# A feed-forward of eight experts recast in 22 full chunks, with the gate applied before the down product, in a two-layer perceiver kernel

## The chip, the cores and the metric

The kernel runs on one core of a Trainium2 chip. The core has four computing engines that run their own instruction streams and meet only at semaphores: TensorE (PE, with PEld for its weight loads), VectorE (DVE), ScalarE (ACT) and GpSimd (POOL). SyncE (SP) issues DMAs. Matmuls write to PSUM, eight banks of 512 fp32 columns on 128 partitions; VectorE and ScalarE read it. The metric is the device time of one execution in microseconds (us).

## The reference, cut to what matters

The model has two layers on 1024 tokens (32 by 32) of width 128. Each layer has a cross attention, an attention and an expert stage, each on a layernormed copy of x, its result added to x. The change touches three of the six.

```python
# layer 0, differential attention (8 heads of 2x128), sequences of 32 tokens
attn = softmax(A1) - lam * softmax(A2);  O = attn @ V     # then RMS norm per head, @ Wo
# layer 0, feed-forward: 8 experts, 2 chosen per token by gates, HID = 352
for e in range(E):
    gu = normed @ gate_up_weight[e].T                     # 704 rows: gate 352, up 352
    hidden = silu(gu[..., :352]) * gu[..., 352:]
    moe_out = moe_out + combine[..., e, None] * (hidden @ down_weight[e].T)
x = x + (normed_input + clip(residual_alpha, -0.5, 2.0) * moe_out)
# layer 1, expert attention: 8 experts, each an attention of 16 heads of 8, gated
for each expert:  out = out + (softmax(q k) v @ ow.T + ob) * g[..., None]
```

## The kernel before, in words

Everything is fp32 and x stays in SBUF, transposed (`S.xT`, features by tokens), for the whole program. A stage is a Python function that writes one stream per engine; the order in a stream is written out by hand, and semaphores set the meeting points. Tokens go in two halves of 512 (`HALF`) or eight tiles of 128 (`NT`).

**Differential attention, `diff_stage`.** Eight tiles, software-pipelined. PE's order in one turn is: `y` of tile n-4 (L884), `o` of n-3 (L868), `score` of n-1 (L850), `z` of n-2 (L860), `r` of n (L839). In `z` the attention of a tile stands transposed in `at`, 128 keys by 8 heads by 128 queries. Of each head's 128x128 block only the four 32x32 blocks on the diagonal are not zero, since a sequence has 32 tokens. Two matmuls of 128 rows by 512 columns cover four heads each, into `z_ps` and `y_ps[0]`. ScalarE copies the first (L906), VectorE the second (L973). VectorE's order in a turn is the softmax of the score (L947 to L958), the `z` copy (L973), then the copies of `r` (L943).

**Feed-forward, `ffn_stage`.** After a norm (block `f2n`), a loop over the eight experts. An expert's 352 hidden rows are three chunks of 128, 128 and 96. For each half and chunk (a unit, six per expert, 48 in all) PE makes a gate product (L1185) and an up product (L1186) of 512 columns, ScalarE takes the silu (L1206), VectorE multiplies by the up product into `hid` (L1227). Then PE makes 24 down products (L1194) of 128 columns, token tile by token tile, with `hid` as the stationary operand, and VectorE adds them, scaled by the token's gate, to `acc` (L1237). Gates are a number per token there, on the partitions. The choice of the two experts (`top_two`, 19 small VectorE operations in two parts, `firsts` and `seconds`, after `shifts`) runs behind the first expert's units. At the end `acc` is transposed on PE in a block of its own (L1265), scaled and added to x in two VectorE steps a half (L1275, L1278), and the norm `n3` follows. Weights come per expert, by SP; ScalarE issues the loads of `yT` and `ytm` for the next stage.

**Expert attention, the last stage (names `e5d_`).** 64 tiles of 128 tokens, one expert per four. PE's order in turn n is: scores of tile n (L2030, `s_ps`), transpose of the output of n-3 (L2039), a projection for a later expert or the output product (`project` L1966, L1869, L1972, `add_output` L1998), the attention product of n-2 (L2063, `o_ps`), and four transposes of the probabilities of n-1 (L2077, `t_ps`). ScalarE copies `t_ps` to `pt` (L2123), then the output transpose to `ot` (L2129), then saves the projection, then takes the exponential (L2139). VectorE: maximum (L2155), subtraction (L2159), reciprocal (L2174), scaling (L2179), copies of values (L1849). The output transpose is written to the first 128 columns of `t_ps`, so PE waits ahead of it until the `pt` copy has read that bank.

## Time and profile before

| | |
|---|---|
| runs, us | 795.92, 796.24, 791.14; median 795.92 |
| profiled execution, us | 795.41, its span 793.6 |
| PE busy | 678.6 us (86%) |
| VectorE, ScalarE, GpSimd busy | 457.9 (58%), 356.2 (45%), 121.3 us (15%) |
| differential attention, its tile loop | 160.6 to 269.5 us of the span |
| feed-forward, first gate product to the norm's end | 293.8 to 434.3 us |
| expert attention, its tiles | 581.0 to 790 us |
| granted clock, mean | 0.926 |

The profiled execution is 1.8 us longer than its span, and 0.5 us under the median. Busy time says which engine has most to do, not which one is waited for; that is read from what ended each idle time, which the timeline shows in brackets.

### The profile page before, as it was taken

What the parts mean: (1) busy time and instruction counts of PE and PEld (TensorE: products, weight loads), DVE (VectorE), ACT (ScalarE), POOL (GpSimd) and SP (SyncE); (2) the same over time, 40 slices, a digit from 0 to 9 for tenths busy, and PEclk for the clock granted to TensorE, in tenths of its full rate; (3) what the DMA queues carried; (4) which work ended last, traced back from release to release, by engine and by line L of the source; (5) the groups of instructions that cost most, each with busy time, mean ns of one, the idle gap of its engine ahead of it and who ended that gap; (6) DMA issues with size and microseconds to landing.
All of it is one profiled execution on the core that took longest, in us unless ns stands there. A gap on an engine that the chain in (4) does not pass through costs nothing. (4 is left out here: it accounts for less than half of the span.)

```text
span 793.6 us, 16914 instructions
## 1 busy us (share of the span) xinstructions
PE 678.6 (86%) x6445; PEld 413.4 (52%) x6445; DVE 457.9 (58%) x1173; ACT 356.2 (45%) x846; POOL 121.3 (15%) x230
## 2 busy tenths in 40 slices
PE   4779998879998869999997786497879999999986
PEld 1346664567866635566554442395345554545542
DVE  3978954355655226334344424854486878878883
ACT  4557874325565443221222225203455665656552
POOL 0223331011222100000000000380021212212210
PEclk9868999899999979999999658899998999999997
DMA  7920000000000069301100000002000000001000
GB/s 245 286 94 1 3 1 2 0 1 1 1 1 1 0 161 207 87 28 33 51 0 0 1 1 2 0 1 107 1 22 19 18 29 24 22 29 35 24 17 15
DMA packets 8893, 31.18 MB, mean 39 GB/s; under 512 B 2545, under 2 KB 4721, under 8 KB 8049
## 3 DMA queue, kind: packets, MB, share of 16 engines
q1 hardware_dynamic: 8592, 23.40, 9.3%
q10 hardware_dynamic: 226, 6.77, 3.9%
q8 instruction: 49, 0.80, 0.4%
q14 instruction: 26, 0.21, 0.1%
HBM read 25.70 MB, written 0.52 MB: 33 GB/s over the span
## 5 line engine op out<-in xcount | busy, mean ns | idle before, releaser
L1206 ACT ACTIVATE f2b_sil<-f2b_g_ps 128x512 f32<-128x512 f32 (+1 forms) x48 | 28.6, 596 | 94.5 <-PE f2b_u_ps L1186 94.5
L1849 POOL COPY vblk<-e5d_v 32x128 f32<-32x128 f32 x128 | 37.0, 289 | 196.8 <-ACT e5d_v L2104 143.7
L1227 DVE TENSOR_TENSOR f2b_hid<-f2b_sil,f2b_u_ps 128x512 f32<-128x512 f32 (+1 forms) x48 | 32.8, 686 | 53.8 <-ACT f2b_sil L1206 53.8
L1185 PE MATMUL f2b_g_ps<-f_xr,f_gu_w 128*128 128x512 f32 (+1 forms) x96 | 50.2, 604 | 1.1 <-DVE f2b_hid L1227 1.1
L1186 PE MATMUL f2b_u_ps<-f_xr,f_gu_w 128*128 128x512 f32 (+1 forms) x96 | 49.7, 600 | 0.0
L2155 DVE TENSOR_REDUCE e5d_nmax<-e5d_s_ps 128x16 f32<-128x512 f32 x64 | 44.2, 691 | 7.3 <-PE e5d_s_ps L2030 4.7
L1643 POOL TENSOR_TENSOR r4b_m<-r4b_bt,const 128x512 f32<-128x512 f32 x8 | 10.8, 1375 | 239.0 <-DVE r4b_bt L1671 239.0
L1194 PEld LDWEIGHTS f2b_d_ps<-f_down_w,f2b_hid 128*128 128x128 f32 (+1 forms) x384 | 44.1, 191 | 4.0 <-issue 4.0
L2139 ACT ACTIVATE e5d_p<-e5d_p 128x512 f32<-128x512 f32 x64 | 40.2, 628 | 13.3 <-DVE e5d_p L2159 13.3
L2159 DVE TENSOR_TENSOR e5d_p<-e5d_s_ps,e5d_nmax 128x512 f32<-128x512 f32 x64 | 44.3, 691 | 2.2
L1194 PE MATMUL f2b_d_ps<-f_down_w,f2b_hid 128*128 128x128 f32 (+1 forms) x384 | 44.2, 274 | 0.0
L2030 PE MATMUL e5d_s_ps<-kblk,e5d_qt 64*32 64x256 f32 x1024 | 42.9, 392 | 1.2 <-DVE e5d_t_p L1088 1.2
L2077 PE MATMUL e5d_t_o_ps<-const,e5d_p 128*128 128x128 f32 x256 | 42.3, 288 | 0.2
L2063 PEld LDWEIGHTS e5d_t_o_ps<-vblk,e5d_pt 128*32 128x32 f32 x2048 | 22.8, 112 | 36.4 <-issue 31.8
L2123 ACT COPY e5d_pt<-e5d_t_o_ps 128x512 f32<-128x512 f32 x64 | 37.0, 578 | 10.2 <-PE e5d_t_o_ps L2077 10.2
L2039 PE MATMUL e5d_t_o_ps<-const,e5d_on 128*128 128x128 f32 x64 | 19.4, 304 | 20.6 <-ACT e5d_pt L2123 16.9
L2039 PEld LDWEIGHTS e5d_t_o_ps<-const,e5d_on 128*128 128x128 f32 x64 | 8.9, 139 | 49.1 <-DVE e5d_on L2179 48.3
L839 PEld LDWEIGHTS d1b_r_ps<-xn,d_wkq 128*128 128x128 f32 x256 | 30.7, 191 | 6.9 <-issue 4.8
L839 PE MATMUL d1b_r_ps<-xn,d_wkq 128*128 128x128 f32 x256 | 32.3, 281 | 1.9 <-PEq L733 1.0
L2174 DVE RECIPROCAL e5d_rsum<-e5d_t_o_ps 128x16 f32<-128x16 f32 x64 | 16.4, 257 | 28.4 <-PE e5d_t_o_ps L2063 28.3
L868 PE MATMUL d1b_o_ps<-wd,d1b_z 128*128 128x256 f32 x128 | 31.1, 386 | 1.7 <-ACT d1b_junk L923 1.6
L2129 ACT COPY e5d_ot<-e5d_t_o_ps 128x128 f32<-128x128 f32 x64 | 17.0, 265 | 33.9 <-PE e5d_t_o_ps L2039 33.9
(413 smaller groups left out, 1458.8 us busy)
## 6 DMA issues: line engine op xcount, KB each, us to landing
wd<-in_wd SPq DMA_DIRECT2D x1, 5120.0 KB, 35.6
kblk<-e5d_kt SPq DMA_DIRECT2D x120, 32.0 KB, 1.9
ytm<-in_y_tm ACTq DMA_DIRECT2D x1, 3492.0 KB, 34.3
yT<-in_y_t ACTq DMA_DIRECT2D x1, 3084.0 KB
f_gu_w<-in_gate_up SPq DMA_DIRECT2D x8, 352.0 KB, 3.0
ytm<-in_y_tm SPq DMA_DIRECT2D x1, 2619.0 KB, 24.2
w<-in_qkvo SPq DMA_DIRECT2D x1, 2060.0 KB, 8.0
f_down_w<-in_down SPq DMA_DIRECT2D x8, 192.0 KB, 3.0
```

The costliest lines, as they stand in the source:

```text
L839: mm = nc.tensor.matmul(r_ps[g % 2][:, j * 128:(j + 1) * 128], wkq[:, 4 * g + j, :], S.xn[:, t * 128:(t + 1) * 128], start=True, stop=True)
L1185: nc.tensor.matmul(g_ps[u % 2][0:m, :], gu_w[:, k, c * 128:c * 128 + m], x, start=True, stop=True)
L1186: nc.tensor.matmul(u_ps[u % 2][0:m, :], gu_w[:, k, HID + c * 128:HID + c * 128 + m], x, start=True, stop=True).then_inc(gu_ready, 1)
L1194: mm = nc.tensor.matmul(d_ps[h][:, j * 128:(j + 1) * 128], hid[0:m, h, c, j * 128:(j + 1) * 128], down_w[0:m, k, c * 128:(c + 1) * 128], s ...
L1227: nc.vector.tensor_tensor(hid[0:m, h, c, :], sil[0:m, u % 2, :], u_ps[u % 2][0:m, :], ALU.mult).then_inc(hid_ready, 1)
L1849: return engine(to, v_sb[b * NQ:(b + 1) * NQ, u % 2, :, j * NQ:(j + 1) * NQ] .rearrange("p t (g d) -> p t g d", g=4))
L2030: mm = nc.tensor.matmul(s_ps[n % 2][b * NQ:(b + 1) * NQ, s, 0:HALF // 2], qt[rows, u % 2, at:at + NQ], S.kblk[rows, u % 2, :, at:at + NQ], ...
L2077: mm = nc.tensor.transpose(t_ps[:, g * 128:(g + 1) * 128], p[:, t % 2, 4 * g:4 * g + 4, :].rearrange("p h k -> p (h k)"), C("ident"))
L2123: nc.scalar.copy(pt[:, t % 2, :, :].rearrange("p g q -> p (g q)"), t_ps[:, :]).then_inc(pt_saved, 1)
L2139: nc.scalar.activation(p[:, n % 2, :, :], p[:, n % 2, :, :], ACT.Exp, scale=DHS ** -0.5).then_inc(e_ready, 1)
L2155: nc.vector.tensor_reduce(both, scores(n), AX.X, ALU.max).then_inc(max_ready, 1)
L2159: nc.vector.tensor_tensor(by_pair(p, n), scores(n), both.unsqueeze(3).to_broadcast([128, 2, HS // 2, NQ]), ALU.subtract).then_inc(sub_read ...
```

## The change

**Differential attention.** `at` holds 64 columns per head: an upper pair of sequences (partitions 0 to 63) and a lower pair (64 to 127) lie over the same columns. The two `z` matmuls take 64 rows each and 512 columns, one for each pair. The copies out write 64 columns of every head in place of 512 in a row.

**Feed-forward.** The 8 times 352 hidden rows are taken as one row of 2816, 22 full chunks of 128 across the experts' borders, so 44 units. The gates are transposed on PE to experts by tokens (L1197 of the new file), written to DRAM and read back by GpSimd's queue over all 128 partitions, 512 KB an expert, four experts held (`gate_bc`). VectorE multiplies `hid` by them in place, eight units behind; a chunk that crosses a border is two or three instructions of fewer rows. The down product then is one matmul of 512 columns a unit, with the weights stationary, and all 22 chunks add up in one PSUM bank a half. The result has its features on the partitions, so the transposes, `acc` and its additions go. GpSimd adds `S.xn` to `S.xT` early. The norm `n3` runs in the same block. The loop is unrolled, all weights have their own place, and SP issues the `yT` and `ytm` loads, behind the weights. `firsts` come ahead of the first `hid`, `seconds` behind the second.

**Expert attention.** The output transpose goes to columns 256 to 383 of `o_ps`. PE no longer waits there for the `pt` copy; the attention product waits for the copy of the last output (`ot_saved`).

```diff
@@ diff_stage
-        at = sb("at", [128, 2, HD * 128])
+        at = sb("at", [128, 2, HD * 2 * NQ])
...
+            of_pair = lambda t, g: z_sb[:, t % 2, :].rearrange("p (h q) -> p h q", h=HD)[:, :, 64 * g:64 * g + 64]
...
-                                nc.tensor.matmul(z_ps[g][:, :], xtm[:, t, :], at[:, t % 2, g * HALF:(g + 1) * HALF],
+                                rows = slice(64 * g, 64 * g + 64)
+                                nc.tensor.matmul(z_ps[g][:, :], xtm[rows, t, :], at[rows, t % 2, :],
                                                  start=True, stop=True).then_inc(z_ready, 1)
...
@@ ffn_stage, tensor
+                for n in range(UNITS + DOWN_LAG):
+                    if n < UNITS:
...
+                        if n >= 2:
+                            pe.wait_ge(hid_ready, n - 1)
+                        nc.tensor.matmul(g_ps[:, n % 2, :], w[:, c // 2, at:at + 128], half(xr, h), start=True, stop=True)
+                        nc.tensor.matmul(u_ps[:, n % 2, :], w[:, c // 2, at + 128:at + 256], half(xr, h),
+                                         start=True, stop=True).then_inc(gu_ready, 1)
+                    if n == TURN_AT:
+                        pe.wait_ge(gates_ready, 1)
...
+                    if n >= DOWN_LAG:
...
+                        pe.wait_ge(gated, GATED[m + 1])
+                        nc.tensor.matmul(y_ps[:, h, :], w[:, c // 2, at:at + 128], hid[:, m % RING, :],
+                                         start=(c == 0), stop=(c == CHUNKS - 1)).then_inc(y_ready, 1)
@@ ffn_stage, sync and gpsimd
+                sp.wait_ge(bc_in[HELD - 1], 16)
+                for n in range(FIRST, PAIRS):
+                    sp.dma_start(w[:, n, :], dram["ffn"][n, :, :]).then_inc(w_in[n], 16)
+                sp.dma_start(S.yT[0:DC, :], dram["y_t"][0:DC, :]).then_inc(S.yt_in, 16)
...
+                def broadcast(e):
+                    pool.dma_start(gate_bc[:, e % HELD, :], dram["gates"][e:e + 1, :].partition_broadcast(128)).then_inc(bc_in[e], 16)
+                pool.wait_ge(turn_saved, NH2)
+                pool.dma_start(dram["gates"][:, :], gates_t[:, :]).then_inc(gates_out, 16)
+                pool.wait_ge(gates_out, 16)
+                for e in range(EXPERTS):
...
@@ ffn_stage, vector
+                shifts(dve)
+                firsts(dve)
+                for n in range(UNITS + GATE_LAG):
+                    if n == 2:
+                        seconds(dve)
+                    if n < UNITS:
+                        dve.wait_ge(sil_ready, n + 1)
+                        if n >= RING:
+                            dve.wait_ge(y_ready, n - RING + 1)
+                        nc.vector.tensor_tensor(hid[:, n % RING, :], sil[:, n % 2, :], u_ps[:, n % 2, :],
+                                                ALU.mult).then_inc(hid_ready, 1)
+                    if n >= GATE_LAG:
...
+                        for e, rows in segments(c):
+                            dve.wait_ge(bc_in[e], 16)
+                            nc.vector.tensor_tensor(hid[rows, m % RING, :], hid[rows, m % RING, :],
+                                                    gate_bc[rows, e % HELD, h * HALF:(h + 1) * HALF], ALU.mult).then_inc(gated, 1)
...
+                    dve.wait_ge(y_ready, UNITS - 1 + h)
+                    nc.vector.scalar_tensor_tensor(out=half(S.xT, h), in0=y_ps[:, h, :], scalar=alpha[:, 0:1],
+                                                   in1=half(S.xT, h), op0=ALU.mult, op1=ALU.add).then_inc(added, 1)
@@ expert attention, tensor
-                        pe.wait_ge(pt_saved, min(t + 2, TILES))
...
-                        nc.tensor.transpose(t_ps[:, 0:128], on[:, t % 2, :], C("ident")).then_inc(ot_ready, 1)
+                        nc.tensor.transpose(o_ps[:, 256:384], on[:, t % 2, :], C("ident")).then_inc(ot_ready, 1)
...
                             pe.wait_ge(on_ready, t)
+                            pe.wait_ge(ot_saved, t)
...
-                        if t >= 2:
-                            pe.wait_ge(ot_saved, t - 1)
```

`UNITS` is 44, `GATE_LAG` 8, `DOWN_LAG` 9, `RING` 14, `HELD` 4, `TURN_AT` 5, `FIRST` 4.

How the streams move, first PE at the first expert of the feed-forward, before (units, then the down products of each half):

```order
L1185 MATMUL f2b_g_ps<-f_xr,f_gu_w 96x512
L1186 MATMUL f2b_u_ps<-f_xr,f_gu_w 96x512
L1194 MATMUL f2b_d_ps<-f_down_w,f2b_hid 128x128 x12
L1194 MATMUL f2b_d_ps<-f_down_w,f2b_hid 128x128 x12
L1185 MATMUL f2b_g_ps<-f_xr,f_gu_w 128x512
```

and at the end of the new feed-forward (L1190 is the gate, L1191 the up, L1205 the down product):

```order
L1205 MATMUL f2b_y_ps<-f2b_hid,f_w 128x512
L1190 MATMUL f2b_g_ps<-f_xr,f_w 128x512
L1191 MATMUL f2b_u_ps<-f_xr,f_w 128x512
L1205 MATMUL f2b_y_ps<-f2b_hid,f_w 128x512 x10
```

The 24 narrow down products of an expert have become one wide product a unit, nine units behind, and ten of them stand in a row at the end.

VectorE at that end of the feed-forward, in the new kernel (L1258 makes `hid`, L1266 multiplies by the gates, L1272 adds to x):

```order
L1258 TENSOR_TENSOR f2b_hid<-f2b_sil,f2b_u_ps 128x512
L1266 TENSOR_TENSOR f2b_hid<-f2b_hid,f2b_gate_bc 128x512 x3
L1266 TENSOR_TENSOR f2b_hid<-f2b_hid,f2b_gate_bc 32x512 x2
L1266 TENSOR_TENSOR f2b_hid<-f2b_hid,f2b_gate_bc 64x512
L1266 TENSOR_TENSOR f2b_hid<-f2b_hid,f2b_gate_bc 32x512 x2
L1266 TENSOR_TENSOR f2b_hid<-f2b_hid,f2b_gate_bc 64x512
L1266 TENSOR_TENSOR f2b_hid<-f2b_hid,f2b_gate_bc 128x512 x4
L1272 SCALAR_TENSOR_TENSOR xT<-f2b_y_ps,f2b_alpha,xT 128x512 x2
```

Behind the last `hid` stand 13 gate multiplies, where before there were eight additions to `acc` and a new block.

## Rows read from the trace of the kernel before

**Rows 1.** Stretch: us, then busy of PE, PEld, DVE, ACT, POOL, clock, DMA share, GB/s.
```profile
328.10:343.75 15.65, 15.65 (x75) 9.59 (x74) 6.46 (x14) 3.57 (x6) 0.00 (x0) 1.00 0.12 36
...
422.40:434.30 11.90, 6.56 (x16) 2.71 (x16) 5.46 (x11) 5.00 (x7) 0.00 (x0) 0.86 0.00 0
...
669.00:693.00 24.00, 22.12 (x456) 11.98 (x454) 19.55 (x50) 14.61 (x32) 4.60 (x16) 1.00 0.09 25
```

**Rows 2.** Timeline, one turn of differential attention: start, us, engine, line, count, [idle before <-releaser].
```profile
208.64 1.06 PE L850 MATMUL d1b_s_ps<-d1b_r,xn 128*32 128x512 f32 x8
...
209.63 1.12 PE L860 MATMUL d1b_z_ps<-d_at,d_xtm 128*128 128x512 f32 x2
...
210.60 1.02 PE L860 MATMUL d1b_y_ps<-d_at,d_xtm 128*128 128x512 f32 x2
...
213.58 0.68 DVE L943 COPY d1b_r<-d1b_r_ps 128x512 f32<-128x512 f32 x1
...
214.31 0.97 PEld L839 LDWEIGHTS d1b_r_ps<-xn,d_wkq 128*128 128x128 f32 x8 [0.16 <-DVE d1b_r L943]
```

**Rows 3.** Timeline, the `y` step behind the last `z`.
```profile
259.73 2.05 PE L884 MATMUL d1b_y_ps<-d_wvo,d1b_z 128*128 128x128 f32 x16 [0.78 <-DVE d1b_z L973]
```

**Rows 4.** Timeline, the first expert of the feed-forward.
```profile
293.83 2.05 PE L1185 MATMUL f2b_g_ps<-f_xr,f_gu_w 128*128 128x512 f32 x2
...
297.26 1.02 PE L1185 MATMUL f2b_g_ps<-f_xr,f_gu_w 128*128 128x512 f32 x2
...
298.97 1.02 PE L1185 MATMUL f2b_g_ps<-f_xr,f_gu_w 128*96 128x512 f32 x2
...
299.80 0.69 DVE L1227 TENSOR_TENSOR f2b_hid<-f2b_sil,f2b_u_ps 128x512 f32<-128x512 f32 x1 [1.03 <-ACT f2b_sil L1206]
...
310.53 0.22 DVE L1073 TENSOR_REDUCE f2b_top<-f2b_rest 128x8 f32<-128x64 f32 x1
...
312.83 0.22 DVE L1107 TENSOR_TENSOR f_gates<-f2b_p,f2b_row 128x64 f32<-128x64 f32 x1
```

**Rows 5.** Timeline, the down products of one expert.
```profile
338.50 5.52 PE L1194 MATMUL f2b_d_ps<-f_down_w,f2b_hid 128*128 128x128 f32 x48
```

**Rows 6.** Timeline, last addition to x and end of two norms.
```profile
275.58 0.69 DVE L1029 TENSOR_TENSOR xT<-d1c_x,xT 128x512 f32<-128x512 f32 x1 [1.09 <-PE d1c_x L1022]
...
280.97 0.69 DVE L183 TENSOR_TENSOR xn<-n_centred,n_inv 128x512 f32<-128x512 f32 x1 [0.55 <-ACT n_inv L171]
...
426.92 0.69 DVE L1278 TENSOR_TENSOR xT<-xT,f2c_moe 128x512 f32<-128x512 f32 x1
...
433.57 0.69 DVE L183 TENSOR_TENSOR xn<-n_centred,n_inv 128x512 f32<-128x512 f32 x1 [0.55 <-ACT n_inv L171]
```

**Rows 7.** Groups by line, VectorE, 280 to 440 us: busy us, mean ns, idle.
```profile
L1278 DVE TENSOR_TENSOR xT<-xT,f2c_moe 128x512 f32<-128x512 f32 x2 | 1.4, 692 | 0.1
```

**Rows 8.** DMA issues of the page: count, size of each, us to landing.
```profile
kblk<-e5d_kt SPq DMA_DIRECT2D x120, 32.0 KB, 1.9
...
f_gu_w<-in_gate_up SPq DMA_DIRECT2D x8, 352.0 KB, 3.0
...
mask<-in_mask SPq DMA_DIRECT2D x2, 260.0 KB, 11.8
```

**Rows 9.** Timeline, one tile of expert attention.
```profile
675.22 0.66 PE L2030 MATMUL e5d_s_ps<-kblk,e5d_qt 64*32 64x256 f32 x16
675.45 0.58 ACT L2123 COPY e5d_pt<-e5d_t_o_ps 128x512 f32<-128x512 f32 x1
...
676.17 0.30 PE L2039 MATMUL e5d_t_o_ps<-const,e5d_on 128*128 128x128 f32 x1 [0.29 <-ACT e5d_pt L2123]
...
677.84 0.26 DVE L2174 RECIPROCAL e5d_rsum<-e5d_t_o_ps 128x16 f32<-128x16 f32 x1 [0.41 <-PE e5d_t_o_ps L2063]
...
678.28 0.66 PE L2030 MATMUL e5d_s_ps<-kblk,e5d_qt 64*32 64x256 f32 x16
```

**Rows 10.** Group of the page, the output transposes.
```profile
L2039 PE MATMUL e5d_t_o_ps<-const,e5d_on 128*128 128x128 f32 x64 | 19.4, 304 | 20.6 <-ACT e5d_pt L2123 16.9
```

More of the change, by code:

```diff
@@ L30 @@
 HID = 352
-HCH = [128, 128, 96]
 HS, DHS = 16, 8
@@ new lines, in ffn_stage, with segments @@
+            l_ready, gu_ready, sil_ready, hid_ready, gated, turned, turn_saved, y_ready, alpha_ready, added = (
+                sem(n) for n in ("l", "gu", "sil", "hid", "gated", "turned", "turns", "y", "alpha", "added"))
+            base_ready, gates_out = sem("base"), sem("gates_out")
+            bc_in = [sem(f"bc_in{e}") for e in range(EXPERTS)]
+            block = inner.enter_context(nc.Block())
+            def segments(c):
+                at, end = c * 128, c * 128 + 128
+                while at < end:
+                    e = at // HID
+                    row = at - c * 128
+                    n = min(end, (e + 1) * HID) - at
+                    if row % 64 == 32:
+                        n = min(n, 32)
+                    yield e, slice(row, row + n)
+                    at += n
@@ L1154, in _ @@
+            GATED = [0]
+            for c in range(CHUNKS):
+                for h in range(NH2):
+                    GATED.append(GATED[-1] + len(list(segments(c))))
             @block.tensor
@@ new lines, in _ @@
+            @block.scalar
+            def _(act):
+                exponents(act)
+                for n in range(UNITS):
+                    act.wait_ge(gu_ready, n + 1)
+                    nc.scalar.activation(sil[:, n % 2, :], g_ps[:, n % 2, :], ACT.Silu).then_inc(sil_ready, 1)
+                    if n == TURN_AT:
+                        for k in range(NH2):
+                            act.wait_ge(turned, k + 1)
+                            nc.scalar.copy(half(gates_t, k), lt_ps[0:EXPERTS, k, :]).then_inc(turn_saved, 1)
```

182 lines of the change are left out of this document (58 added, 124 removed).

## The prediction

> **What bounds the kernel now.** The program is a row of stages, so each changed stage is read alone. I read first busy time in stretches, then what ended PE's idle time in the timeline, then the other engine's rows that stand behind it.
>
> In the feed-forward PE is busy 15.65 of 15.65 us an expert at full clock, VectorE 6.46 [rows 1]: PE's own work is the bound, and only less of it helps. In the last stage PE is busy 22.12 of 24.00 us and VectorE 19.55 [rows 1]. PE's idle time there stands ahead of the output transpose: 16.9 us over 64 tiles ended by ScalarE's `pt` copy [rows 10]; in one tile the copy runs 675.45 to 676.03, and the transpose starts at 676.17 although the scores ended at 675.88 [rows 9]. In differential attention the last quarter of `r` waits for VectorE: its copy of `r` ends at 214.26 and PE's next weight load starts at 214.31 [rows 2]. This bound does not pass through `z`.
>
> **Differential attention.** A `z` step is two products of 512 columns, 0.86 us of issue each with two records (209.63 to 211.46 with the weight load, against the next products) [rows 2]. If the two 64-row products ran side by side, 0.86 us a tile would go from PE, 6.9 us over eight tiles. But from the end of the scores (209.70) VectorE works through the softmax, the `z` copy and the `r` copy until 214.26, 4.6 us, whatever PE does in between, and the last quarter of `r`, then `y`, `o` and the next scores come after it [rows 2]. A shorter `z` becomes idle time there. It pays only where no score stands beside it: behind the last `z` PE waited 0.78 us for VectorE's copy of that `z` [rows 3], which now can start 0.86 us sooner, and in the first tiles some 0.5 us. I take 1.3 us, with bounds of -1 (the copies out now write 64 columns of a head at a time, and no row shows one) and 6.9 us.
>
> The Trainium skill, "TensorE: Matmul & The Clock Gate", Part 3 on packing small matmuls, says that products on different row groups run at once, about 4 ns apart. The score products of [rows 9], eight on 64 rows and 32 columns, agree: 16 records of nearly 0.4 us each end within 0.66 us. Taken alone the rule would save 6.9 us; by the wait behind VectorE it saves about 1.3, and I go by the wait.
>
> **Feed-forward, the work of PE.** A unit (gate and up) takes 298.97 - 297.26 = 1.71 us [rows 4], so a product of 512 columns 0.857. An expert's down products take 15.65 - 6 x 1.713 = 5.4 us, 0.112 a record (48 of them, [rows 5]). Before: 48 x 1.713 + 8 x 5.4 = 125.3 us. After: 44 x (1.713 + 0.857) = 113.1 us. The rest is the order in time:
>
> - Start. The gate and up products start at 293.83 and run cold until 297.26 [rows 4], as now. `shifts`, one exponential and `firsts` now precede the first `hid`; eleven small VectorE operations at 0.257 us (ten take 310.53 to 313.05, [rows 4]) and one on ScalarE last until about 297.3, and the first `hid` was due at 298.1: nothing lost. The second `hid` ends at 300.49 [rows 4].
> - `seconds`, ten operations, 2.5 us, hold the third `hid` until 303.75, and unit 4 waits for it: it starts at 303.85, not 302.4. Loss 1.4 us. Units 4 and 5 end at 307.3, eight transposes at 0.11 us at 308.2, units 6 to 9 at 315.0.
> - Gates. ScalarE's two copies behind the silu of unit 5 end at 309.3 (0.6 us each, as in [rows 9]). No row shows a DMA from GpSimd. By the nearest rows a small one lands in 1.9 and one of 352 KB in 3.0 us [rows 8], so the first expert's gates stand at 314.2, or near 315 with the size scaled up to 512 KB. VectorE multiplies unit 0 after `hid` of unit 8, until 315.5. The first down product starts near 315.9: loss 0.9 us.
> - Then PE is the bound: VectorE has a `hid` and on the mean 60/44 gate multiplies a unit at 0.692 us for an operation with both inputs in SBUF [rows 7], 0.72 with the gap. That is 1.70 us against 2.57. Only a chunk with three pieces needs 2.9, twice in a row, and `hid` is due 2 us ahead. Until unit 43 is issued: 316.8 + 34 x 1.713 + 33 x 0.857 = 403.3.
> - End. VectorE makes the last `hid` by 404.8 (1.5 us behind the unit, as in [rows 4]), and then 13 gate multiplies, 9.4 us, to 414.2. Ten down products would take 8.6 us and end at 412; they follow VectorE and end at 415.2. The addition of the second half ends near 416.0. Cost of the tail 3.2 us.
> - Norm. From the last addition to the norm's end 5.4 us in a warm stretch (276.27 to 281.66) and 6.65 in a cold one (427.61 to 434.26, clock 0.86 with [rows 1]) [rows 6]. I take 5.7: end at 421.7, before 434.3.
>
> Gain 12.6 us. Bounds: 8 (gates late by 2, tail fed at a lower clock, cold norm) and 14.5 (no tail loss beyond 1.5).
>
> Costed at nothing: the silu table load (hidden behind unit 0), SP's seven later weight loads, behind the fourth broadcast (about 322) and needed from unit 16 (about 334), and `yT` and `ytm` behind them, 6.6 MB with 2.75 MB of weights; at the 117 GB/s that 352 KB in 3.0 us is [rows 8] that is 80 us, to 405, and they are read after 434 now. If that cover were gone, the next stage would wait.
>
> **Expert attention.** The transpose now waits only for VectorE's scaling (L2179), which follows the reciprocal and is done while the scores run. Gone is the 16.9 us of [rows 10], plus what a matmul starts before its predecessor's modelled end, 0.07 us a tile; less what comes next. Late next is VectorE: the 24 us hold eight tiles and a little, 2.98 us each, so 19.55 us are 2.43 a tile, and six handovers of 0.03 us make 2.61. PE's period would be 2.98 - 0.28 = 2.70. So VectorE has 0.1 us of slack, and the new wait (`ot_saved`) is met some 0.5 us early, since a projection of 0.86 us lies between. Some tiles at either end gain nothing. I take 15.5 us, bounds 8 and 19.
>
> **Sum.** 1.3 + 12.6 + 15.5 = 29.4 us off the profiled 795.4, that is 766 us. The median of the runs is 0.5 us above that execution, one run 4.8 below, so 766 stands for the median too.
>
> **Rivals.**
> - *VectorE becomes the bound of the last stage.* Ahead of the reciprocal it waits 0.41 us for PE in the tile of [rows 9]; if 0.17 to 0.24 of that stays in the loop, the period is 2.78 to 2.85 and the gain 8 to 12 us. For it: 19.55 of 24. Against it: the reciprocal doesn't depend on the subtraction ahead of it. Time 771.
> - *`z` pays in full*, because VectorE's chain moves up with earlier `z` data. Against it: its copies stand back to back behind the softmax [rows 2]. Time 760. That the two products don't run side by side at all leaves my sum 1 us higher.
> - *The first gates come late.* `mask` took 11.8 us for 260 KB [rows 8]. If the first broadcast takes 12 us rather than 3, VectorE stands at unit 0's multiply, in order, and so do the next `hid` and PE. Time 775.
> - *The broadcasts are slow and become the bound; slower than before.* Each sends one 4 KB row to 128 partitions, eight in all on one queue, and weights of unit 16 on wait for the fourth. At X us each the last expert's gates stand at 311 + 8X, and the work behind them takes some 15. It decides from X = 15 us, where the stage takes what the last stage gives; at 20 us (the rate of `mask`, doubled size) the end is at 486 instead of 415 and the time 837. For it: the `mask` row. Against it: 352 KB in 3.0 us.
>
> The Trainium skill, "DMA: Bandwidth & Descriptors", section on one DMA's anatomy, gives for a DMA from GpSimd about 2.0 us plus bytes over 436 GB/s. That is an estimate of 3.2 us for 512 KB and 2.1 for 32 KB; with them the first gates would stand at 314.6, and no run here shows it yet.
>
> **Chances.** Forecast 0.62 (760 to 771), VectorE bound 0.16, `z` in full 0.06, late gates 0.08, slow broadcasts 0.03, something I don't see 0.05. The forecast's own bounds give 760 to 778 (2 + 14.5 + 19 us off on the one side, 1.3 + 8 + 8 on the other); with the rivals at 760, 771 and 775, a range of 757 to 778, a little beyond the lower bound for the full `z` on top, leaves out less than 2 in 10. One per cent, 8 us, is about what a measurement tells from no change. Faster by more: 0.94; within: 0.03; slower by more: 0.03.
>
> **What would show it.** In the new profile the feed-forward from the first gate product to the norm's end lasts 128 us, not 140.5, with PE idle only near unit 4, near the first down product and among the last nine; a PE idle time of more than 3 us that ends with a gate multiply means late gates. A tile of the last stage takes 2.70 us and the transposes' idle time ended by ScalarE is gone; 2.80 with PE's load waiting for VectorE is the first rival. A turn of differential attention still takes 12.5 us, with about 1 us of new idle time ahead of the last quarter of `r`; 11.7 makes the second rival right. The forecast is wrong outright if a single stage that wasn't changed moves, or if the clock in the last stage falls below 1.00.

## The result, and the profile after

Four executions of the changed kernel took 772.59, 763.64, 767.74 and 763.78 us, median 765.76; four of the kernel before had the median 793.62. The ratio is 0.966, 95% interval 0.959 to 0.974. The forecast was 766, in a range of 757 to 778. All ratios in this text leave out runs that took over 1.5% longer than the fastest of the same kernel (one of the changed kernel again, two of the feed-forward alone, two of the two products in the wait); medians and ranges include them.

The profiled execution is the first of the four, 772.59 us, with a span of 770.9. It has to be read against the profiled one of before, 795.41 and 793.6, whose mean granted clock is nearly the same (0.923 and 0.926). There the gain is 22.8 us, where the sum of the prediction was 29.4. The stage lengths say where the sum was wrong. The first fence is the view by stretches of the kernel after; its columns are the stretch in us of the span, its length and PE's busy time, then busy times of PEld, DVE, ACT and POOL (numbers of instructions in brackets), granted clock, DMA share and GB/s. The stretches are: a piece behind the first down product, then the feed-forward (first gate product to the norm's end), the middle up to the first score of the last stage, and the last stage.

```profile
318.00:320.00 2.00, 2.00 (x3) 0.68 (x3) 0.00 (x0) 0.00 (x0) 0.00 (x0) 0.50 0.40 164
293.23:427.36 134.13, 124.62 (x281) 51.74 (x281) 75.07 (x129) 33.75 (x55) 4.98 (x9) 0.97 0.39 103
427.36:574.34 146.98, 114.90 (x672) 70.01 (x673) 71.34 (x134) 46.36 (x87) 23.27 (x16) 0.83 0.04 15
574.34:770.90 196.56, 182.54 (x3640) 100.89 (x3639) 160.82 (x407) 115.47 (x243) 36.87 (x127) 0.96 0.09 26
```

The same view of the kernel before, over the same three stages:

```profile
293.83:434.26 140.43, 133.95 (x593) 80.14 (x593) 59.69 (x140) 36.41 (x58) 0.00 (x0) 0.98 0.27 65
434.26:580.98 146.72, 113.77 (x673) 68.77 (x673) 71.34 (x133) 46.35 (x87) 23.29 (x16) 0.83 0.04 15
580.98:793.60 212.62, 184.72 (x3640) 100.76 (x3639) 160.62 (x407) 116.06 (x243) 36.55 (x127) 0.96 0.08 24
```

| stage | before | after | gain | predicted |
|---|---|---|---|---|
| all ahead of the first gate product | 293.83 | 293.23 | 0.6 | 1.3 |
| feed-forward | 140.43 | 134.13 | 6.3 | 12.6 |
| middle, unchanged | 146.72 | 146.98 | -0.3 | 0 |
| expert attention | 212.62 | 196.56 | 16.1 | 15.5 |

The first row is a loose one: in the other profiles of this study the time ahead of the first gate product is 293.8 to 295.4 us with the old `z` and the old order of VectorE's copies and 292.3 to 294.9 with the new `z` in that order. It is measured more closely below.

The gain expected of the feed-forward came only by half. Its groups on the page of the kernel after (line, engine, shapes, count, then busy us, mean ns, and the idle time before it with what ended it), and a DMA issue (count, size, us to landing):

```profile
L1205 PE MATMUL f2b_y_ps<-f2b_hid,f_w 128*128 128x512 f32 x88 | 45.1, 606 | 5.9 <-DVE f2b_hid L1266 5.4
L1190 PE MATMUL f2b_g_ps<-f_xr,f_w 128*128 128x512 f32 x88 | 47.1, 617 | 1.1 <-DVE f2b_hid L1258 1.1
f2b_gate_bc<-gates POOLq DMA_DIRECT2D x8, 512.0 KB, 5.4
```

The 1.1 us of L1190 is unit 4 behind `seconds`, for which 1.4 us were forecast. The other 5.4 us stand before down products and end with gate multiplies: 1.9 ahead of the first, 1.0 in the loop, and 2.6 among the last ten, where the forecast had them. The timeline of the kernel after (start, duration, engine, line, operation, and in brackets the idle time before it) has them:

```profile
308.84 0.72 POOL L1237 DMA_DIRECT2D gates<-f2b_gates_t  x1 [16.38 <-ACT f2b_gates_t L1217]
...
311.42 2.14 POOL L1234 DMA_DIRECT2D f2b_gate_bc<-gates  x4 [1.86 <-DMA gates<-f2b_gates_t]
...
315.87 0.69 DVE L1266 TENSOR_TENSOR f2b_hid<-f2b_hid,f2b_gate_bc 128x512 f32<-128x512 f32 x1 [1.49 <-DMA f2b_gate_bc<-gates]
...
316.61 1.26 PE L1205 MATMUL f2b_y_ps<-f2b_hid,f_w 128*128 128x512 f32 x2 [1.87 <-DVE f2b_hid L1266]
...
317.66 1.91 PE L1190 MATMUL f2b_g_ps<-f_xr,f_w 128*128 128x512 f32 x2
...
320.99 1.02 PE L1205 MATMUL f2b_y_ps<-f2b_hid,f_w 128*128 128x512 f32 x2
...
361.47 1.12 PE L1205 MATMUL f2b_y_ps<-f2b_hid,f_w 128*128 128x512 f32 x2 [0.86 <-DVE f2b_hid L1266]
...
408.93 1.02 PE L1205 MATMUL f2b_y_ps<-f2b_hid,f_w 128*128 128x512 f32 x2
...
410.37 8.58 DVE L1266 TENSOR_TENSOR f2b_hid<-f2b_hid,f2b_gate_bc 128x512 f32<-128x512 f32 x13
...
426.67 0.69 DVE L182 TENSOR_TENSOR xn<-f2b_g_ps,n_inv 128x512 f32<-128x512 f32 x1 [0.55 <-ACT n_inv L170]
```

Three things are to be seen. The gates come late: store issued at 308.84, broadcast at 311.42, first multiply at 315.87, and PE waits 1.87 us for it at 316.61. Behind that wait a gate product takes 1.91 us and not 1.02, with the clock at 0.50, and the second down product comes 4.38 us after the first, where a turn of three products is 2.57. And from 320.99 to 408.93 PE makes 33 turns in 87.94 us, where 33 times 2.573 is 84.9: 3.0 us are lost in between, most visibly at 361.47. (The brackets show only 1.0 of the 3.0: the ends of matmuls are modelled, so I go by starts.) The end is as forecast: 18.4 us from the last down product of the loop (408.93) to the norm's end (427.36).

In expert attention a tile now starts every 2.7 us, and between 600 and 740 us PE has no idle time at all. The kernel after, by stretch, then one tile in the timeline, then the group of the output transposes by line (the kernel before is [rows 1, 9, 10]):

```profile
600.00:740.00 140.00, 140.00 (x2895) 76.82 (x2895) 124.00 (x307) 93.58 (x195) 28.68 (x99) 1.00 0.10 29
...
650.80 0.66 PE L2024 MATMUL e5d_s_ps<-kblk,e5d_qt 64*32 64x256 f32 x16
651.03 0.57 ACT L2115 COPY e5d_pt<-e5d_t_o_ps 128x512 f32<-128x512 f32 x1
...
651.39 0.33 PE L2032 MATMUL e5d_t_o_ps<-const,e5d_on 128*128 128x128 f32 x1
...
653.53 0.66 PE L2024 MATMUL e5d_s_ps<-kblk,e5d_qt 64*32 64x256 f32 x16
...
L2032 PE MATMUL e5d_t_o_ps<-const,e5d_on 128*128 128x128 f32 x64 | 21.2, 332 | 4.0 <-DVE e5d_on L2171 4.0
```

The transpose (L2032) starts at 651.39, while ScalarE's copy from 651.03 is still running, and has no bracket; before, it waited for that copy [rows 9, 10]. Of the 20.6 us of idle time ahead of the transposes 4.0 are left, and none of them ends with ScalarE.

In differential attention the two 64-row products of each pair start 0.01 us apart, and the time from the first `z` product to `r` is 1.06 us. But PE now waits within `r`, and VectorE's copy of `r` still ends what it waits for last (timeline of the kernel after, as against [rows 2]):

```profile
209.49 0.69 PE L862 MATMUL d1b_z_ps<-d_at,d_xtm 64*128 64x512 f32 x1
209.50 0.69 PE L862 MATMUL d1b_y_ps<-d_at,d_xtm 64*128 64x512 f32 x1
...
210.55 3.33 PE L840 MATMUL d1b_r_ps<-xn,d_wkq 128*128 128x128 f32 x24
...
212.72 0.97 PEld L840 LDWEIGHTS d1b_r_ps<-xn,d_wkq 128*128 128x128 f32 x8 [0.31 <-ACT d1b_r L900]
...
212.84 0.68 DVE L975 COPY d1b_z<-d1b_y_ps 128x512 f32<-128x512 f32 x1
213.44 0.68 DVE L945 COPY d1b_r<-d1b_r_ps 128x512 f32<-128x512 f32 x1
...
214.17 0.97 PEld L840 LDWEIGHTS d1b_r_ps<-xn,d_wkq 128*128 128x128 f32 x8 [0.48 <-DVE d1b_r L945]
214.18 1.05 PE L840 MATMUL d1b_r_ps<-xn,d_wkq 128*128 128x128 f32 x7 [0.29 <-DVE d1b_r L945]
```

The weight loads wait 0.31 us for ScalarE's copy and 0.48 us for VectorE's, where only 0.16 us stood before. From the start of the scores to the load behind VectorE's copy it is 5.67 us in both kernels (208.64 to 214.31, 208.50 to 214.17).

From the first `r` product of the stage to the end of the norm behind it the stage takes 121.06 us in the kernel before (160.60 to 281.66) and 120.71 in the kernel after (160.49 to 281.20). In the other profiles with VectorE's copies in their old order it is 121.14 and 121.23 us with the old `z`, and 120.67 to 120.71 with the new one. So the new `z` gives 0.35 to 0.56 us.

### The profile page after: what moved, and what is told of

Same layout as the page of the kernel before. It is cut to its first block and busy times, and to the rows that moved or that the text cites. A ratio compares the mean times of both kernels' runs of the same rounds, so it can differ in the third digit from the quotient of the medians.

```text
span 770.9 us, 15968 instructions
## 1 busy us (share of the span) xinstructions
PE 664.5 (86%) x6133; PEld 383.0 (50%) x6133; DVE 472.6 (61%) x1153; ACT 351.3 (46%) x842; POOL 128.3 (17%) x241
## 5 line engine op out<-in xcount | busy, mean ns | idle before, releaser
L1213 ACT ACTIVATE f2b_sil<-f2b_g_ps 128x512 f32<-128x512 f32 x44 | 26.3, 597 | 87.0 <-PE f2b_u_ps L1191 87.0
L1258 DVE TENSOR_TENSOR f2b_hid<-f2b_sil,f2b_u_ps 128x512 f32<-128x512 f32 x44 | 30.2, 687 | 50.3 <-ACT f2b_sil L1213 50.3
L1205 PE MATMUL f2b_y_ps<-f2b_hid,f_w 128*128 128x512 f32 x88 | 45.1, 606 | 5.9 <-DVE f2b_hid L1266 5.4
L1190 PE MATMUL f2b_g_ps<-f_xr,f_w 128*128 128x512 f32 x88 | 47.1, 617 | 1.1 <-DVE f2b_hid L1258 1.1
L1191 PE MATMUL f2b_u_ps<-f_xr,f_w 128*128 128x512 f32 x88 | 46.6, 612 | 0.0
L2057 PEld LDWEIGHTS e5d_t_o_ps<-vblk,e5d_pt 128*32 128x32 f32 x2048 | 23.0, 112 | 38.9 <-issue 29.8
L1266 DVE TENSOR_TENSOR f2b_hid<-f2b_hid,f2b_gate_bc 128x512 f32<-128x512 f32 (+3 forms) x60 | 40.5, 684 | 2.1 <-DMA f2b_gate_bc<-gates 1.5
L2057 PE MATMUL e5d_t_o_ps<-vblk,e5d_pt 128*32 128x36 f32 x2048 | 30.1, 202 | 4.2 <-ACT e5d_ot L2121 2.7
L1843 DVE COPY vblk<-e5d_v 32x128 f32<-32x128 f32 x128 | 29.6, 231 | 3.7 <-ACT e5d_v L1914 1.3
L1205 PEld LDWEIGHTS f2b_y_ps<-f2b_hid,f_w 128*128 128x128 f32 x88 | 15.6, 190 | 31.2 <-DVE f2b_hid L1266 23.6
L603 POOL TENSOR_TENSOR c0b_ksq<-c0b_kraw 128x257 f32<-128x257 f32 x32 | 19.7, 617 | 64.7 <-ACT c0b_kraw L569 64.7
```

Of the source, the lines that this page charges most:

```text
L1190: nc.tensor.matmul(g_ps[:, n % 2, :], w[:, c // 2, at:at + 128], half(xr, h), start=True, stop=True)
L1191: nc.tensor.matmul(u_ps[:, n % 2, :], w[:, c // 2, at + 128:at + 256], half(xr, h), start=True, stop=True).then_inc(gu_ready, 1)
L1205: nc.tensor.matmul(y_ps[:, h, :], w[:, c // 2, at:at + 128], hid[:, m % RING, :], start=(c == 0), stop=(c == CHUNKS - 1)).then_inc(y_ready, 1)
L1266: nc.vector.tensor_tensor(hid[rows, m % RING, :], hid[rows, m % RING, :], gate_bc[rows, e % HELD, h * HALF:(h + 1) * HALF], ALU.mult).then ...
L1843: return engine(to, v_sb[b * NQ:(b + 1) * NQ, u % 2, :, j * NQ:(j + 1) * NQ] .rearrange("p t (g d) -> p t g d", g=4))
L2057: mm = nc.tensor.matmul(o_ps[b * NQ:(b + 1) * NQ, g * 36:(g + 1) * 36], pt[:, t % 2, g, b * NQ:(b + 1) * NQ], S.vblk[:, t // 4 % 2, t % 4 ...
```

## The experiments

My theory: `z` gives next to nothing because VectorE's copies hold the turn; the feed-forward gives about 6 us and loses the rest to gates that stand one unit too close to the down products; the output transpose gives the larger part. Rivals: `z` pays in full, or the feed-forward gives its 12.6 us and another stage takes them back.

**The changed kernel again.** No edit.

> The changed kernel once more, on the chip of the three runs after it. Theory: in its profile the feed-forward gave 6.3 us (140.4 to 134.1 us from the first gate product to the norm's end) and not 12.6, the last stage gave 16.0, differential attention 0.7, 23 us in all. If so, the sum of the three parts alone is this kernel's gain: 23 to 28 us here. The stretch behind the first down product was at half clock (0.50) for some 3 us; if that is chance, a second profile may not show it; if it follows from the stall of PE ahead of it, it does.

Median 763.82 (761.96 to 774.59, 4 runs), before 794.85 in 19; ratio 0.963 (0.953 to 0.972). The profiled execution has a span of 762.5, 8.4 us shorter than the first. By stretches, of this second profile of the changed kernel:

```profile
318.00:320.00 2.00, 2.00 (x5) 1.02 (x6) 1.11 (x2) 0.00 (x0) 0.00 (x0) 1.00 1.02 397
...
294.28:427.01 132.73, 123.38 (x281) 51.38 (x281) 75.08 (x129) 33.74 (x55) 4.96 (x9) 0.98 0.39 104
427.01:566.00 138.99, 106.39 (x673) 64.95 (x673) 70.94 (x133) 46.34 (x87) 23.29 (x16) 0.89 0.04 16
566.00:762.50 196.50, 182.54 (x3640) 100.81 (x3639) 160.62 (x407) 115.37 (x243) 36.53 (x127) 0.96 0.09 26
```

Expert attention is the same to 0.1 us. The feed-forward is 1.4 us shorter: the clock stays at 1.00 behind the wait, which gives 1.7 us, and the first down product comes 0.3 us later. The middle, code that nobody changed, is 8.0 us shorter, with a clock of 0.89 against 0.83. The median gain, 31.0 us, lies outside the 23 to 28 expected; the 8.0 us of the middle are more than that miss. From here on I compare stage lengths between profiles, and medians only beside them.

**Each part alone**, on the kernel before:

```diff
# z alone
-                                nc.tensor.matmul(z_ps[g][:, :], xtm[:, t, :], at[:, t % 2, g * HALF:(g + 1) * HALF],
+                                rows = slice(64 * g, 64 * g + 64)
+                                nc.tensor.matmul(z_ps[g][:, :], xtm[rows, t, :], at[rows, t % 2, :],
...
# feed-forward alone: the changed kernel with differential and expert attention of before
...
# output transpose alone
-                        pe.wait_ge(pt_saved, min(t + 2, TILES))
-                        nc.tensor.transpose(t_ps[:, 0:128], on[:, t % 2, :], C("ident")).then_inc(ot_ready, 1)
+                        nc.tensor.transpose(o_ps[:, 256:384], on[:, t % 2, :], C("ident")).then_inc(ot_ready, 1)
...
```

> The kernel before with only the two 64-row z products. Theory (VectorE's chain is the bound): 0.5 to 1 us faster, a turn stays at 12.5 us. Rival (z pays in full): 6 to 7 us faster, a turn of 11.7 us.

796.08 us against 794.85, ratio 1.002 (0.997 to 1.007). A turn takes 12.50 us (scores at 210.24 and 222.74), as before. `z` alone gives nothing that the medians can tell. The stage to the end of its norm takes 120.67 us, 0.4 to 0.6 less than in the profiles with the old `z`, all of it outside the regular turns.

> The kernel before with only the new feed-forward. Theory: 6 to 8 us faster. Rival, my recorded sum, if the profile of the changed kernel was a bad draw: 12 to 13 us faster.

790.21 us, ratio 0.992 (0.987 to 0.997). Its stage takes 132.15 us. The two profiles of the kernels that keep the old stage beside it, `z` alone and transpose alone, have 139.66 and 139.32 there. So the new feed-forward gives 7.2 to 7.5 us in this profile, where the clock stays up, and gave 6.3 in the first pair, where it falls behind the wait. The interval of the ratio allows 2 to 10 us off the whole, so the forecast of 12.6 is refuted, and nothing is given back elsewhere that the stages would show.

> The kernel before with only the output transpose in the other bank. Theory: the last stage's pitch falls from 2.98 to 2.71 us a tile, 15 to 17 us faster. Rival (the gain came from a warmer clock in the changed kernel): under 12 us.

777.23 us, ratio 0.982 (0.974 to 0.990). The last stage takes 196.8 us (573.38 to 770.2) against 212.6 in the kernel before and 213.2 in the two kernels above: 16 us. The three parts alone add up to 21 us by their medians and to 24 by their stages (0.4 + 7.3 + 16), against 31.0 for the whole kernel by its median; the two lengths of the middle are enough to make such a difference.

**The down products ten units behind.** The gate multiply of unit m comes in VectorE's turn m + 8, behind that turn's `hid`; the down product of unit m stands in PE's turn m + 9. In a chunk of two or three pieces the multiply takes 1.4 or 2.1 us rather than 0.7. One unit more should hide that and the late gates:

```diff
-            GATE_LAG, DOWN_LAG, RING, HELD = 8, 9, 14, 4
+            GATE_LAG, DOWN_LAG, RING, HELD = 8, 10, 14, 4
```

> The changed kernel with DOWN_LAG 10 in place of 9: every down product one unit later behind its gate multiply, and the first one too. Theory: the missing 6 us are the one unit between gate multiply and down product. At the first down product PE would go on with unit 10, the stall of 1.9 us and the half clock behind it (1.8 us) go, and so do the 3.1 us lost at chunks with two or three pieces: 5 to 6.5 us faster than the changed kernel, with the tail as before. Rival (VectorE's amount of work, not its order, is short): 0 to 2 us faster.

766.28 us (759.38 to 768.63, 4 runs), before 796.25; ratio 0.962 (0.952 to 0.972). The median is no better than that of the changed kernel, but the stage is. By stretch and from the timeline of this kernel:

```profile
293.49:420.41 126.92, 121.41 (x281) 52.01 (x281) 74.98 (x129) 33.75 (x55) 4.98 (x9) 0.98 0.41 109
```

```profile
316.91 1.13 PE L1205 MATMUL f2b_y_ps<-f2b_hid,f_w 128*128 128x512 f32 x2 [0.19 <-DVE f2b_hid L1266]
...
401.99 1.88 PE L1205 MATMUL f2b_y_ps<-f2b_hid,f_w 128*128 128x512 f32 x4
```

The feed-forward takes 126.9 us, 5.8 less than the 132.7 of the second profile. Some 0.5 of the 5.8 is not the edit's: in the second profile the stage starts more slowly, and unit 4 begins 10.54 us behind the first gate product, here and in the first profile 10.1. The first down product comes 23.4 us behind the first gate product, as in the first profile (316.61 - 293.23) and 0.3 us sooner than in the second, but one more unit is done by then (1.7 us) and the wait is 0.19 and not 1.7 to 1.9. From 316.91 to 401.99 there are 33 turns in 85.08 us, where 84.9 is PE's own work: the 3.0 us are gone. The rest is one more down product (0.86) in the tail, which VectorE's 13 multiplies set anyway. The middle is one of the long ones in this profile, 150.3 us at a granted clock of 0.80. Three of the four executions took 765 to 769 us and one 759.4, so the median probably hides the gain behind a long middle.

**Two products in the wait.** Ahead of the first down product PE makes two full products of no use (into the bank of the gate transposes), so that it is not idle there:

```diff
                         m = n - DOWN_LAG
+                        if m == 0:
+                            pe.wait_ge(turn_saved, NH2)
+                            for k in range(2):
+                                nc.tensor.matmul(lt_ps[:, 1, :], w[:, 0, 0:128], half(xr, 0), start=True, stop=True)
```

> The changed kernel with two more products of 512 columns on PE ahead of the first down product, into a bank that is free; their result is not used. Theory (the half clock follows from PE's stall there): they fill the stall of 1.9 us, the clock stays at 1.00 behind it, and the kernel is about 1.8 us faster in spite of 1.7 us more work. Rival (the clock fell for another reason): the half clock stays, time the same or slower.

772.56 us (761.83 to 775.24, 6 runs), ratio 0.973 (0.965 to 0.982). The stage takes 132.4 us, and the clock stays at 1.00 behind the first down product. This decides nothing: without the two products the clock stayed up too in the profiles of the kernel again, of the feed-forward alone and of two kernels below, and fell in two others. The wait was 1.71 us in one that stayed up, 2.02 in another, 1.87 in one that fell; its length doesn't tell them apart.

**The `r` copy ahead of the `z` copy on VectorE**, in the changed kernel and in the kernel before:

```diff
+                        if "z" in names and "r" in names:
+                            z, r = turn[names.index("z")], turn[names.index("r")]
+                            turn = [s for s in turn if s[0] not in ("z", "r")] + [("r1", r[1]), z, ("r3", r[1])]
...
```

> The changed kernel with VectorE's first copy of r ahead of its copy of z in each turn of differential attention. Theory: VectorE's chain (softmax, z copy, r copy) is what hides the shorter z. The last quarter of r then starts about 0.6 us sooner, where PE and ScalarE are next: a turn of 11.9 in place of 12.5 us, 3 to 4 us faster. Rival (PE's own order bounds the turn): no change.

> The kernel before with the same swap on VectorE and the old z. Theory: PE's z is 0.86 us longer there and fills the time, so the swap alone gives under 1 us. Rival: the swap alone gives the 3 to 4 us, and the change of z has no part in it.

In the changed kernel: 760.22 us (759.06 to 760.67, 4 runs), ratio 0.957 (0.949 to 0.966). In the kernel before: 795.51, ratio 0.999 (0.994 to 1.004). The timeline of the changed kernel with this edit:

```profile
206.31 1.06 PE L851 MATMUL d1b_s_ps<-d1b_r,xn 128*32 128x512 f32 x8
...
208.36 4.22 PE L840 MATMUL d1b_r_ps<-xn,d_wkq 128*128 128x128 f32 x32
...
210.65 0.69 DVE L953 COPY d1b_r<-d1b_r_ps 128x512 f32<-128x512 f32 x1
211.25 0.68 DVE L983 COPY d1b_z<-d1b_y_ps 128x512 f32<-128x512 f32 x1
...
218.26 1.06 PE L851 MATMUL d1b_s_ps<-d1b_r,xn 128*32 128x512 f32 x8
```

All 32 products of `r` now run in one row without a bracket, and a turn takes 11.95 us (206.31 to 218.26) instead of 12.50. The stage to the end of its norm takes 117.4 us instead of 120.7, which is 3.3 of the 3 to 4 us expected. The kernel before with the same edit:

```profile
209.63 1.06 PE L850 MATMUL d1b_s_ps<-d1b_r,xn 128*32 128x512 f32 x8
...
212.45 3.89 PE L839 MATMUL d1b_r_ps<-xn,d_wkq 128*128 128x128 f32 x32
...
222.01 1.06 PE L850 MATMUL d1b_s_ps<-d1b_r,xn 128*32 128x512 f32 x8
```

A turn takes 12.38 us, and the stage 120.7 us as against 121.1. The faster `z` alone gives 0.00, the earlier copy alone 0.12, both together 0.55 us a turn: PE's row of work and VectorE's were nearly equally long, and each hid what the other gained.

**Two repairs of the feed-forward, and all together.** First, `seconds` in three parts behind the second, third and fourth `hid`. In this kernel the second choice is added to the first twice, so the gates are other numbers, and VectorE has one operation of 0.23 us more:

```diff
-                    if n == 2:
-                        seconds(dve)
+                    if n in (2, 3, 4):
+                        seconds.part(dve, n - 2)
...
```

> The changed kernel, with the ten VectorE operations of seconds given out in three parts, behind the second, third and fourth hid, rather than all behind the second. Theory: unit 4 waits no longer for the third hid (1.10 us in the trace of the changed kernel), but the gates don't stand earlier, because the last part of seconds now ends later; so the first down product still stands some 23.4 us behind the first gate product and the wait ahead of it grows from 1.7 to about 2.8 us. The stage from the first gate product to the norm's end stays at 132.6 us. Rival, by the term of 1.4 us in the prediction: the stage takes 131.2 us.

766.37 us in two runs, ratio 0.965 (0.952 to 0.978). Unit 4 no longer waits. The stage takes 131.9 us, between the two expectations (132.6 and 131.2): the gates are stored 14.9 us behind the first gate product (309.23 against 294.33) and not 15.6 to 16.1 as in the changed kernel, and the wait at the first down product grew to 2.02 us. Against the second profile, whose stage starts about as slowly (unit 3 begins 7.56 us behind the first gate product, here 7.62), some 0.8 of the 1.1 arrived. The gain is small beside what executions differ by: the feed-forward alone had 132.15 us without this edit.

Second, chunk 19's gate multiplies on GpSimd:

```diff
+                            nc.gpsimd.tensor_tensor(hid[rows, m % RING, :], hid[rows, m % RING, :],
+                                                    gate_bc[rows, e % HELD, h * HALF:(h + 1) * HALF], ALU.mult).then_inc(gated_pool, 1)
...
```

> The changed kernel, with the four gate multiplies of chunk 19 (units 38 and 39) made by GpSimd, which has nothing to do then, in place of VectorE. Theory that the tail is VectorE's 13 multiplies: nine are left, 2.6 us less, and PE's last ten down products then end by their own work, so the last down product ends about 2 us earlier; the stage takes 130.5 us in place of 132.6. Rival: GpSimd's multiply (1.05 to 1.27 us for 128 by 512 in the trace) slows VectorE's while both run, or comes late for units 38 and 39; then 132.6 or more.

769.25 us in two runs, ratio 0.969 (0.957 to 0.980); the stage takes 134.2 us, with the clock at half behind the first wait as in the first profile (134.1). So it gains nothing. GpSimd and VectorE in the timeline of this kernel:

```profile
398.13 9.28 POOL L1259 TENSOR_TENSOR f2b_hid<-f2b_hid,f2b_gate_bc 32x512 f32<-32x512 f32 x6 [22.32 <-issue]
...
403.05 3.22 DVE L1286 TENSOR_TENSOR f2b_hid<-f2b_hid,f2b_gate_bc 64x512 f32<-64x512 f32 x2
...
406.33 1.12 PE L1211 MATMUL f2b_y_ps<-f2b_hid,f_w 128*128 128x512 f32 x2 [1.84 <-DVE f2b_hid L1286]
```

The chunk has six pieces, not four, and they take 9.28 us. While they run, two multiplies of VectorE take 3.22 us where they take 1.40 in the changed kernel, and PE waits 1.84 us for them. The tail is shorter by as much: the first of the last additions to x starts 9.4 us behind the loop's last down product (411.59), not 11.3. The rival held.

Then all four edits (the ten-unit distance, the earlier `r` copy, the three parts, GpSimd), first with that second addition and then without:

> The changed kernel with four edits together: down products ten units behind (stage 126.9 us in the profile of that edit alone), the first quarter of r copied ahead of z on VectorE (turn 11.96 us rather than 12.51), seconds in three parts, and chunk 19's gate multiplies on GpSimd. Theory: the feed-forward takes 126.9 - 2 for the tail = 125 us from the first gate product to the norm's end, with 0 to 1.4 us more off for unit 4 as the first down product now has slack, so 123.5 to 125; differential attention 3.3 us less than in the changed kernel. Against the changed kernel 12 us less in all, 752 to 754, and 0.948 of the kernel before. Rival: the gates of the third part come too late and eat what the lag gave: 128 us for the stage and 757.

> The four edits of e11_best again, now with one addition of the second choice to the first where the kernel before it made that addition twice (so 10 VectorE operations in the three parts, not 11). Theory: nothing that PE waits for changes; the feed-forward takes 123.7 us again, from the first gate product to the norm's end, and the turn of differential attention 11.96 us. The unchanged stretch from there to the first score product of the last stage takes 139 us where its clock stays at full speed and 147 to 150 us where it falls to half, so the time is 751 or 760 us; e11_best gave 760 in each of its four executions, with the clock at half. Rival: the addition that is missing moves the gates and the stage by more than 0.3 us.

The first: 761.17 us (759.60 to 761.55, 4 runs), ratio 0.958 (0.950 to 0.966), feed-forward 123.7 us. The stage is as expected (123.5 to 125), the total is not (752 to 754): its profile has a middle of 148.0 us. The second: 753.93 us (753.12 to 760.62, 6 runs) against 794.73, ratio 0.950 (0.945 to 0.955); four of the six took 753 to 754 us, two 759 to 761. By stretches, of the second, the feed-forward and the last stage:

```profile
288.71:412.49 123.78, 120.95 (x281) 52.29 (x281) 73.42 (x123) 33.74 (x55) 13.85 (x15) 0.98 0.41 111
...
560.67:759.00 198.33, 184.36 (x3640) 101.69 (x3639) 160.61 (x407) 115.50 (x243) 36.53 (x127) 0.94 0.09 25
```

PE is busy 120.95 of 123.78 us. The two repairs that gave 0.8 us or nothing alone give 3.1 together once the down products have a unit of slack (126.9 to 123.8). That is about the 1.1 us of unit 4 and the 1.9 us of the shorter tail; the two were not taken apart with the slack in place. The last stage of this kernel is 1.8 us longer than the 196.5 of the second profile, at a clock of 0.94 for 0.96; on the whole it is the fastest kernel of this study.

## Why the prediction came out as it did

**Expert attention** (15.5 forecast, 16.1 and 16.0 measured). The mechanism and the size held: the wait for the `pt` copy is gone, a tile takes 2.70 to 2.73 us, VectorE is busy 124.0 of 140 us between 600 and 740 and is not waited for long. The rival in which VectorE becomes the bound at 2.80 or more did not occur. One small step missed: the new wait for the copy of the last output was to be met 0.5 us early, but 2.7 us of idle time ahead of the attention products (L2057) end with that copy.

**Differential attention** (1.3 forecast, 0.35 to 0.56 measured from the first `r` product to the norm's end). The mechanism held: the turn stayed at 12.5 us, longer waits for the copies of `r` took the place of the shorter `z`, and moving VectorE's copy freed most of it. The new idle time is 0.6 us of weight loads, half of it ahead of the last quarter of `r` and half one quarter earlier, behind ScalarE; about 1 us was forecast, all ahead of the last quarter. The Trainium skill, "TensorE: Matmul & The Clock Gate", Part 3 on packing small matmuls, says that products on different row groups run at once; the pairs that start 0.01 us apart agree. The size was too large by 0.7 to 0.9 us. The 1.06 us from `z` to `r` instead of 1.83 is a saving of 0.77 and not 0.86, and two gains were put down beside the loop, some 0.5 us in the first tiles and 0.78 behind the last `z` [rows 3]. The first, for which the prediction shows no row, did not come: from the first `r` product to the last tile's first `z` product it is 96.5 us in both profiles. Of the second 0.71 came (from that `z` product to the `y` step 2.66 us before, 1.95 after), and 0.28 of it was gone again by the norm's end.

**The feed-forward** (12.6 forecast, 6.3 measured, 6.6 to 7.7 between profiles where the clock stayed up). Against the forecast length, 127.9 us from 293.8 to 421.7, the stage took 134.1. The term failed in three steps, 6.2 us together in the first profile:

- *Gates.* The first down product was put 22.1 us behind the first gate product; it came at 23.4, 1.3 us later (23.7 in the second profile). I took 1.9 us for a small DMA from the nearest row [rows 8] and 3.0 to 3.6 for the broadcast. The store took 2.6 us until GpSimd went on (308.84 to 311.42), the broadcast 4.4 until VectorE did (to 315.87). The prediction also said "near 315 with the size scaled up"; scaled from 352 to 512 KB the 3.0 us are 4.4, which would have given 315.6 and matched the broadcast. The Trainium skill, "DMA: Bandwidth & Descriptors", section on one DMA's anatomy, gives about 2.0 us plus bytes over 436 GB/s, an estimate of 3.2 us for this size. The trace has 4.4 us for the first and a median of 5.4 for the eight, and the measurement decides.
- *Clock.* Behind that wait PE ran at 0.50 for some 3 us, which cost 1.8 us (4.38 for 2.57). The prediction reckoned with a lower clock only at the tail. It came in two of the six profiles with this wait (the first one and that of GpSimd's multiplies).
- *"Then PE is the bound".* The prediction compared VectorE's mean load of 1.70 us a unit with PE's 2.57 and said that `hid` is due 2 us ahead. That is true of `hid`, and not of the gate multiply, which stands behind `hid` in VectorE's order and is needed in PE's very next turn. In a turn with two or three pieces it is late although VectorE has time to spare on average. It cost 3.0 us over the loop. One unit more between the two took it away, which shows it.

The tail was forecast at 18.4 us from the last down product of the loop to the norm's end, and took 18.4. The wait of unit 4 behind `seconds` was forecast to the tenth (start 10.0 us behind the first gate product, measured 10.1). With the ten-unit distance the stage takes 126.9 us, 1 us less than the 127.9 forecast: the gain of 12.6 was to be had, and the distance of nine units withheld nearly half of it.

**The total.** The sum was made against the profiled 795.4, and like for like it missed by 6.6 us (772.6, not 766). The sum starts from 795.4, an execution with a long middle, while the median of 766 lies between executions at 764 us and one at 772.6. The unchanged middle takes 139 us in some profiles and 147 or more in others, which is very likely what splits the other executions too, and more of the changed kernel's eight executions without an edit fell on the short side (five at 762 to 764 us) than of the kernel before's: of its 49 in the experiments' comparisons, 20 took 787 to 792 and 29 794 to 800. With eight runs that may be chance. So the match of the total to a microsecond is luck: a feed-forward term 6.3 us too large was covered by short middles.

**The rivals.** No full pay of `z`, no broadcasts that bound the stage: the eight land in a median of 5.4 us each, far from the 15 at which they would decide. The late gates came as a mild form of the third rival: 4.4 us, not 12.

**The signs.** Of the signs that the prediction named, the stage of 128 us did not come (134.1), and PE was idle in places that it had not named (361.47 and others in the loop). It also called itself wrong outright if a stage that wasn't changed moves, or if the clock in the last stage falls below 1.00. The middle moved by 0.3 us in the first profile and by 8.0 in the second. That can't be laid on the change: kernels with the old feed-forward have both lengths too (138.6 and 139.1 us with the transpose alone and with the earlier copy alone, 146.7 and 148.8 in the kernel before and with `z` alone). The clock of the last stage is 1.00 between 600 and 740 us in the kernels before and after, and 0.96 over the whole stage in both.

## What to carry to other kernels

Mean loads tell which engine can be the bound, not whether each of its results is in time: for every wait in a software pipeline, take the longest turn of the engine that is waited for, add what stands before the result in its order, and compare that with the distance in the order of the one that waits. Where two engines' rows are nearly equally long, a cut in one shows nothing until the other is cut too, so try them together before you drop either. And compare stage by stage between profiles, with the unchanged stages as a control; a total can be right by a stage that nobody touched.

## What the runs showed of the hardware

- **An unchanged stretch with two lengths.** The middle took 138.6 to 139.2 us in five profiles (the kernel again, transpose alone, two products in the wait, and both with the earlier `r` copy) and 146.7 to 150.3 in the nine others. The granted clock over it is 0.89 to 0.90 in the five and 0.80 to 0.83 in the nine. Between 10 and 28 us into the middle the clock, read in pieces of 6 us, is 0.50 to 0.62 in the nine and 1.00 in the five. By stretches, the first profile of the kernel after, around the fall:

```profile
432.00:436.00 4.00, 1.88 (x31) 1.04 (x35) 1.97 (x7) 1.02 (x4) 0.00 (x0) 1.00 0.01 2
436.00:440.00 4.00, 3.57 (x67) 2.20 (x56) 1.25 (x4) 1.25 (x4) 0.00 (x0) 0.62 0.00 0
440.00:444.00 4.00, 3.57 (x42) 2.15 (x39) 1.40 (x5) 0.91 (x3) 0.00 (x0) 0.50 0.01 4
```

And its second profile, by the same view:

```profile
428.00:432.00 4.00, 4.00 (x8) 1.78 (x8) 1.50 (x2) 0.35 (x2) 0.00 (x0) 0.58 0.00 0
...
440.00:444.00 4.00, 2.92 (x60) 1.70 (x52) 2.36 (x8) 1.81 (x6) 0.00 (x0) 1.00 0.02 4
```

PE's program is the same in both. The second profile has an early fall (0.58) that the first has not, but that isn't what tells them apart: the ten-unit kernel falls early too (0.72 between 418 and 424 us) and has the longest middle. What picks the one or the other was not tried and stays open.
- **GpSimd against VectorE.** Six multiplies of 32 to 64 partitions by 512 columns took GpSimd 1.55 us each, and VectorE's were slowed meanwhile: two took 3.22 us in place of 1.40, and one before them 1.11 in place of 0.69.
- **DMAs from GpSimd.** An issue takes it 0.53 to 0.72 us; 32 KB to DRAM and the go-ahead took 2.6 us, 512 KB spread from one row to all partitions 4.4 us for the first.
